# The second expert stage: two gate banks, ranks in three operations, and a second layer in three fp32r products whose operands ACT and Pool round

## The edit

The second layer's weights are split once into an fp32r high and low part (ACT and Pool), and each chunk's activations likewise (`round_scaled` on ACT, `take_rest` on Pool); three fp32r products stand where one fp32 product stood, 4 slots behind the first products and not 2. The gates are spread into two PSUM banks in turn; the router's logits move into the bank of the transposes to free one. Sigmoid is taken from PSUM without a copy. A rank is made by a difference, a comparison with 0 or a tiny negative number (which decides ties), and a sum: three operations in place of five. The copy of `ps_y` stands before, not behind, the SiLU of its slot, and the slots of the pieces of routing and norm are moved.

```diff
-SLOTS_2 = {"split": (2, 12, 12, 12), "stats": 0, "norm": 0, "turn_x": 0, "route": 1, "score": 2, "turn_y": 4, "stats_y": 5, "rank": 6, "weigh": 11, "turn_gates": 12, "norm_y": 12}
+SLOTS_2 = {"split": (2, 12, 12, 12), "turn_x": 0, "route": 2, "score": 3, "turn_y": 6, "stats_y": 7, "rank": 6, "weigh": 9, "turn_gates": 12, "norm_y": 10}
...
-    BEHIND = 2 if gated else 3
+    BEHIND = 4 if gated else 3
...
+            scaled_hi = sb("scaled_hi", [P, 5, TOK], F32R)
+            scaled_lo = sb("scaled_lo", [P, 5, TOK], F32R)
...
-        ps_gate = psum("ps_gate", [P, 1 if gated else 2, TOK])
+        ps_gate = psum("ps_gate", [P, 2, TOK])
...
+            ps_logits = ps_turn[:, 0:BT * E].rearrange("p (t e) -> p t e", t=BT)
+        GR = 2
...
+            def take_rest(b, c):
+                rows = P if c < chunks - 1 else last_rows
+                pool.wait_ge(scaled_rounded, b.counted(chunks, c + 1))
+                pool.tensor_tensor(scaled_lo[0:rows, place(c), :], scaled[0:rows, place(c), :], scaled_hi[0:rows, place(c), :].bitcast(F32), ALU.subtract).then_inc(scaled_rest, 1)
...
+                    if t.i is None and t.c == 0:
+                        pool.wait_ge(out_hi, 1)
+                        pool.tensor_tensor(w_out_lo[:], w_out[:], w_out_hi[:].bitcast(F32), ALU.subtract).then_inc(out_split, 1)
+                    for s in range(2):
+                        if old.there():
+                            take_rest(old, chunks - 2 + s)
+                    for s in range(2, 8):
+                        if cur.there():
+                            take_rest(cur, s - 2)
...
-                    if positive(count := b.counted(SCALED, g)):
+                    if positive(count := b.counted(SCALED, g - 1)):
                         pe.wait_ge(scaled_done, count)
...
-                    pe.matmul(ps_y[:, 0, :], w_out[0:rows, c, :], scaled[0:rows, place(c), :], start=(c == 0), stop=(c == chunks - 1)).then_inc(second_done, 1)
+                    pe.wait_ge(scaled_rest, b.counted(chunks, c + 1))
+                    pe.matmul(ps_y[:, 0, :], w_out_hi[0:rows, c, :], scaled_hi[0:rows, place(c), :], start=(c == 0), stop=False)
+                    pe.matmul(ps_y[:, 0, :], w_out_lo[0:rows, c, :], scaled_hi[0:rows, place(c), :], start=False, stop=False)
+                    pe.matmul(ps_y[:, 0, :], w_out_hi[0:rows, c, :], scaled_lo[0:rows, place(c), :], start=False, stop=(c == chunks - 1)).then_inc(second_done, 1)
...
+            def round_scaled(b, c):
+                rows = P if c < chunks - 1 else last_rows
+                if c == gates:
+                    act.wait_ge(mixed_done, b.counted(chunks, c + 1))
+                else:
+                    act.wait_ge(scaled_done, b.counted(SCALED, c + 1))
+                if positive(count := b.counted(chunks, place_used(c) + 1)):
+                    act.wait_ge(second_done, count)
+                act.activation(scaled_hi[0:rows, place(c), :], scaled[0:rows, place(c), :], ACT.Copy).then_inc(scaled_rounded, 1)
...
+                if gated and t.i is None and t.c == 0:
+                    act.wait_ge(second_loaded, 16)
+                    act.activation(w_out_hi[:], w_out[:], ACT.Copy).then_inc(out_hi, 1)
                 for s in range(chunks):
-                    if cur.there():
-                        activate(cur, s)
...
                     if gated and s == BEHIND and old.there():
                         act.wait_ge(second_done, old.counted(chunks, chunks))
...
                         act.activation(y_t[:], ps_y[:, 0, :], ACT.Copy).then_inc(y_copied, 1)
+                    if cur.there():
+                        activate(cur, s)
...
+                    if gated and s < 2 and old.there():
+                        round_scaled(old, chunks - 2 + s)
+                    if gated and s >= 2 and cur.there():
+                        round_scaled(cur, s - 2)
...
-                        act.wait_ge(to_score, new.counted(1, 1))
-                        act.activation(shifted[:], logits[:], ACT.Sigmoid).then_inc(score_done, 1)
+                        act.wait_ge(routed, new.counted(1, 1))
...
+                        act.activation(shifted[:], ps_logits, ACT.Sigmoid).then_inc(score_done, 1)
...
                 if 0 in parts:
                     dve.wait_ge(chained, links.made())
-                    dve.tensor_tensor(gt, others, own, ALU.is_gt).then_inc(chained, 1)
+                    dve.tensor_tensor(gt, others, own, ALU.subtract).then_inc(chained, 1)
                     links.next()
                 if 1 in parts:
-                    dve.tensor_tensor(eq, others, own, ALU.is_equal).then_inc(chained, 1)
+                    dve.wait_ge(chained, links.made())
+                    dve.tensor_tensor(gt, gt, ties, ALU.is_gt).then_inc(chained, 1)
                     links.next()
                 if 2 in parts:
-                    dve.wait_ge(chained, links.made())
-                    dve.tensor_tensor(eq, eq, before[:, 0:n, 0:n].unsqueeze(1).to_broadcast(shape), ALU.mult).then_inc(chained, 1)
-                    links.next()
-                if 3 in parts:
-                    dve.wait_ge(chained, links.made())
-                    dve.tensor_tensor(gt, gt, eq, ALU.add).then_inc(chained, 1)
-                    links.next()
-                if 4 in parts:
                     dve.wait_ge(chained, links.made())
                     dve.tensor_reduce(out, gt, AX.X, ALU.add).then_inc(chained, 1)
...
-                dve.tensor_tensor(scaled[:, place(c), :], mixed[:, place(c), :], ps_gate[:, 0, :], ALU.mult).then_inc(scaled_done, 1)
+                if positive(count := b.counted(chunks, place_used(c) + 1)):
+                    dve.wait_ge(scaled_rest, count)
+                dve.tensor_tensor(scaled[:, place(c), :], mixed[:, place(c), :], ps_gate[:, c % GR, :], ALU.mult).then_inc(scaled_done, 1)
```

More of the change, by code:

```diff
@@ L36 @@
 MASKED = -1e30
+TIE = -1.2e-38
 VCOLS = 40 * H
@@ L1195, in expert_stage @@
     per_gate = chunks // E if not gated else 1
-    CHAIN = 27 if gated else 13
+    CHAIN = 23 if gated else 13
     SCALED = gates if gated else chunks
@@ L1227, in expert_stage @@
             scaled = sb("scaled", [P, 5, TOK])
+            scaled_hi = sb("scaled_hi", [P, 5, TOK], F32R)
+            scaled_lo = sb("scaled_lo", [P, 5, TOK], F32R)
             mixed = sb("mixed", [P, 4, TOK])
             y_t = sb("y_t", [P, TOK])
-        else:
-            w_out_hi = sb("w_out_hi", [P, chunks, D], F32R)
-            w_out_lo = sb("w_out_lo", [P, chunks, D], F32R)
+        w_out_hi = sb("w_out_hi", [P, chunks, D], F32R)
+        w_out_lo = sb("w_out_lo", [P, chunks, D], F32R)
+        if not gated:
             hidden_hi = sb("hidden_hi", [P, HR, TOK], F32R)
@@ L1263, in expert_stage @@
         greater = sb("greater", [P, BT, E, E])
-        equal = sb("equal", [P, BT, E, E])
         rank = sb("rank", [P, BT, E])
@@ L1277, in expert_stage @@
         ps_h = psum("ps_h", [P, 2 * NW, TOK])
-        ps_gate = psum("ps_gate", [P, 1 if gated else 2, TOK])
+        ps_gate = psum("ps_gate", [P, 2, TOK])
         ps_y = psum("ps_y", [P, 1 if gated else 2, TOK])
         ps_turn = psum("ps_turn", [P, TOK])
-        ps_logits = psum("ps_logits", [P, BT, E])
-        GR = 1 if gated else 2
+        if not gated:
+            ps_logits = psum("ps_logits", [P, BT, E])
+        else:
+            ps_logits = ps_turn[:, 0:BT * E].rearrange("p (t e) -> p t e", t=BT)
+        GR = 2
         sel_loaded, loaded_first, loaded, cleared = sem("sel_loaded"), sem("loaded_first"), sem("loaded"), sem("cleared")
@@ L1308, in expert_stage @@
         res_ready, out_rstd = sem("res_ready"), sem("out_rstd")
+        scaled_rounded, scaled_rest, out_hi, out_split = sem("scaled_rounded"), sem("scaled_rest"), sem("out_hi"), sem("out_split")
         block = ctx.enter_context(nc.Block())
@@ L1384, in step @@
                     pool.tensor_tensor(weight[:], base[:], shifted[:], ALU.pow).then_inc(score_done, 1)
+                if gated:
+                    cur, old = t.back(1), t.back(2)
+                    if t.i is None and t.c == 0:
[7 more added lines that the diff above has]
+                            take_rest(cur, s - 2)
                 b = t.back(2)
@@ L1391, in step @@
                     pool.tensor_tensor(rstd[:, 1], var_eps[:, 1], neg_half[:], ALU.pow).then_inc(out_rstd, 1)
+                if gated:
+                    for s in range(8, chunks):
+                        if cur.there():
+                            take_rest(cur, s - 2)
             run_turns(pool, step, first, NB, NB + 2, BRING)
@@ L1435, in second_product @@
                         if b.i is None and b.c == 0:
[L1436 to L1440, removed]
+                            pe.wait_ge(out_split, 1)
+                    pe.wait_ge(scaled_rest, b.counted(chunks, c + 1))
                     rows = P if c < chunks - 1 else last_rows
```

(59 more changed lines are left out.)

## The program it belongs to

```python
def _route(x, gate_w, gate_bias):
    logits = jnp.einsum('nh,eh->ne', x.astype(jnp.float32), gate_w)
    scores = jax.nn.sigmoid(logits)
    sb = scores + gate_bias
    gs = sb.reshape(n, G, E // G)
    group_scores = jnp.sum(jax.lax.top_k(gs, 2)[0], axis=-1)
    _, gidx = jax.lax.top_k(group_scores, TOPK_G)
    ...
    masked = jnp.where(emask > 0, sb, -jnp.inf)
    _, tidx = jax.lax.top_k(masked, TOPK)
    w = jnp.take_along_axis(scores, tidx, axis=1)
    w = w / (jnp.sum(w, axis=-1, keepdims=True) + 1e-20)
    return (tidx, w * SCALE)
...
g = jnp.einsum('nh,eih->nei', x, w1)
u = jnp.einsum('nh,eih->nei', x, w3)
hact = jax.nn.silu(g) * u * combine[:, :, None]
y = jnp.einsum('nei,ehi->nh', hact, w2)
shared = jnp.einsum('ni,hi->nh', jax.nn.silu(x @ ws1.T) * (x @ ws3.T), ws2)
return (y + shared).reshape(b, s, h)
...
x = _layernorm(x + _L1_ffn_ref(x, ...), axis=-1)
```

## The kernel as it stood

| | us |
|---|---|
| median of 3 runs | 1663.69 (1661.57 to 1664.89) |
| profiled execution, own time | 1667.06 |
| its span | 1665.4 |
| the stage: first transposes of its x, end of the span | 1325.5, 1665.4 |
| start of the router products of five batches | 1427.94, 1466.42, 1506.59, 1545.74, 1585.92 |
| 1395 to 1432 (37.0): busy PE, DVE, ACT, Pool | 34.35, 30.16, 11.25, 1.02 |
| 1541 to 1578 (37.0): busy PE, DVE, ACT, Pool | 32.92, 27.26, 11.45, 1.01 |

### Its profile

One profiled execution on the slowest core, in us unless ns is written; L12 is line 12 of the kernel. 1 busy time (PEld: TensorE's weight loads), 2 busy tenths in 40 slices (PEclk: granted clock), 3 DMA queues, 4 the chain that ended last, 5 costly groups with the idle time before them and its releaser, 6 DMA issues. The chain is left out here.

```text
span 1665.4 us, 31030 instructions
## 1 busy us (share of the span) xinstructions
PE 1371.1 (82%) x9378; PEld 994.9 (60%) x9441; DVE 1192.8 (72%) x2853; ACT 810.6 (49%) x1510; POOL 568.7 (34%) x925
## 2 busy tenths in 40 slices
PE   3899999998988888459995488888889369989897
PEld 2677677676766666337773366666666246555564
DVE  4788888777787778368884476667667177877775
ACT  1566676665554555247774154455445233333331
POOL 5000001145566666534333455565554200000000
PEclk9999999999999999679998799999999679999999
DMA  5333421112211221134443212122210300000000
GB/s 195 101 108 94 127 89 48 46 46 52 55 45 47 57 51 43 34 108 142 142 145 113 63 46 57 37 58 54 54 44 23 113 21 1 19 19 20 19 25 13
DMA packets 113921, 107.16 MB, mean 64 GB/s; under 512 B 21328, under 2 KB 93328, under 8 KB 113552
## 3 DMA queue, kind: packets, MB, share of 16 engines
q1 hardware_dynamic: 105600, 89.89, 19.6%
q0 software_dynamic: 4672, 11.54, 2.3%
q10 hardware_dynamic: 3536, 4.34, 0.8%
HBM read 47.40 MB, written 37.36 MB: 51 GB/s over the span
## 5 line engine op out<-in xcount | busy, mean ns | idle before, releaser
L922 DVE TENSOR_REDUCE ab_neg_max<-ab_ps_max 128x2 f32<-128x512 f32 (+1 forms) x448 | 298.7, 685 | 95.1 <-PE ab_ps_max L657 57.8
L829 ACT ACTIVATE ab_probs<-ab_ps_exp 128x512 f32<-128x512 f32 (+1 forms) x512 | 271.6, 543 | 143.3 <-PE ab_ps_exp L637 71.9
L657 PE MATMUL ab_ps_max<-k_blocks,ab_q_stack 128*128 128x512 f32 x448 | 219.9, 494 | 20.1 <-DMA k_blocks<-ab_k_stack 16.0
L639 PE MATMUL ab_ps_exp<-ab_q_shift,k_blocks 128*128 128x256 f32 x768 | 208.4, 327 | 1.1 <-ACT ab_probs L829 0.8
L922 DVE TENSOR_REDUCE c_neg_max<-c_ps_max 128x2 f32<-128x512 f32 (+1 forms) x192 | 127.6, 686 | 77.4 <-PE c_ps_max L662 54.7
L829 ACT ACTIVATE c_probs<-c_ps_exp 128x384 f32<-128x384 f32 x256 | 121.6, 490 | 83.2 <-PE c_ps_exp L637 80.6
L639 PEld LDWEIGHTS ab_ps_exp<-ab_q_shift,k_blocks 128*128 128x128 f32 x768 | 148.2, 196 | 16.7 <-issue 3.8
L1524 ACT ACTIVATE e_hidden<-e_ps_h 128x512 f32<-128x512 f32 (+1 forms) x104 | 62.1, 597 | 196.5 <-PE e_ps_h L1414 196.4
L657 PEld LDWEIGHTS ab_ps_max<-k_blocks,ab_q_stack 128*128 128x128 f32 x448 | 89.1, 200 | 59.8 <-DVE ab_neg_max L922 33.4
L1391 POOL TENSOR_TENSOR e_rstd<-e_var_eps,e_neg_half 128x4 f32<-128x4 f32 x8 | 8.1, 1010 | 332.0 <-DVE e_var_eps L1601 332.0
L1442 PE MATMUL e_ps_y<-e_scaled,e_w_out 128*128 128x512 f32 (+1 forms) x208 | 106.5, 595 | 8.4 <-ACT e_y_t L1550 8.4
(11 more groups left out here) (330 smaller groups left out, 3500.3 us busy)
## 6 DMA issues: line engine op xcount, KB each, us to landing
routing_slots_x<-ab_zeros SPq DMA_DIRECT2D x64, 284.0 KB, 3.2
e_w_raw<-in_r_weights SPq DMA_DIRECT2D x23, 514.5 KB, 4.1
k_blocks<-ab_k_stack SPq DMA_DIRECT2D x64, 128.0 KB, 2.5
k_blocks<-c_k_stack SPq DMA_DIRECT2D x64, 128.0 KB, 2.6
e_x_in<-routing_slots_x SPq DMA_DIRECT2D x23, 256.0 KB, 2.6
routing_slots_y<-e_y_rows SPq DMA_DIRECT2D x23, 256.0 KB, 2.0
k_blocks<-ab_k_stack SPq DMA_DIRECT2D x128, 32.0 KB, 2.0
after_stage<-ab_y_out SPq DMA_DIRECT2D x32, 128.0 KB
```

What stands on the lines that cost most here:

```text
L639: ins = pe.matmul(bank[:, kt * S:kt * S + S], keys, m.q_shift[:, b.r, G, :], start=(kt == 0), stop=True, skip_group_check=True)
L657: ins = pe.matmul(bank, queries, blocks, start=True, stop=not causal, skip_group_check=True)
L829: act.activation(m.probs[:, h % (2 * WG), 0:b.layer.EW], ps_exp[:, h % 2, 0:b.layer.EW], ACT.Exp, scale=SCALE).then_inc(exp_done, 1)
L922: dve.tensor_reduce(m.neg_max[:, qt, GH * G + heads.start:GH * G + heads.stop], ps_max[:, n % 2, :].rearrange("p (h k) -> p h k", h=nh), A ...
```

## Measured

The edit cost 1.2% of the run time.

The changed kernel takes 1684.68 us (1682.13 to 1687.49) against 1664.29 us for the kernel before: the ratio is 1.0124, with a 95% interval of 1.0102 to 1.0147. It is 20 us slower where 23 us less was forecast.

The account below looks back on a forecast made before the run. PE was taken as the bound of the second expert stage: 2.2 us a step from the products plus 1.3 from waits, 8 x 3.5 = 28 us less, about 5 given back at the ends, so 23 less: 1641 us, 1627 to 1655.

Parts of the forecast that it names:

- The strongest way to the other side: Second expert stage: Pool's subtractions delay DVE, 0.8 us for each of 13, DVE's step some 38, about 1672 us; slower 0.06.
- Pool's 1.30 and 1.59 us for one form: Pool's subtractions: two durations for one form, read as showing that something disturbs them.
- PE is the bound: Second expert stage, 39.5 us a step: three fp32r products, 0.69 us, replace one fp32 product, 0.86; 2.2 us a step less.
- PE's 2.48: Second expert stage: PE's time in us for a slot without waits, 13 of them making 32.3 us.
- Gate banks, y copy and shorter ranks give 1.3 us a step: PE's waits for scaled chunk and y copy, 2.7 us a step; 1.3 counted, since DVE's long slots still stop PE.
- mostly off the path: DVE's routing: two rank operations of 1.22 us and some small ones go, about 3 us a step, mostly without effect.
- The y copy wait goes: Second gate bank and moved y copy take most of PE's waits for scaled chunk and y copy, 2.7 us a step.
- The ends give back 5 us: Stage ends: ACT handles second weights before the first x, some 3 us; last chunk passes ACT, Pool, four products; about 5 lost.
- the shorter rank chain: Start of the stage: it returns part of the some 3 us that ACT spends on the second weights.
- Both ACT and Pool have room: Per step: ACT's 13 copies of 0.6 us and Pool's 13 subtractions of 1.3 to 1.6 us, 17 to 21 us, fit.

## Afterwards

### Why the prediction was wrong

**The main cause of the measured 20 us is Pool's subtraction of each chunk's low part.** It reads and writes SBUF for 1.3 us, and in this time DVE's operations that have two SBUF inputs, or one and a constant, don't get on. With the subtraction cut from 512 columns to 8 and the rest of the code kept (the low part of the activations is then left out), the changed kernel took 1648.9 us and not 1684.7. Part of that could be that PE is released sooner, but two more runs speak against it as the main cause: with a memset between two such small subtractions, so that Pool took longer per chunk than in the changed kernel, the time was still 16.7 us less, 1668.0 us; and the kernel before, with nothing but a subtraction per chunk added whose result nobody uses, took 1696.6 us and not 1663.5. The sum of DVE's lengthened durations was 38.4 us in the changed kernel and 2.4 us with 8 columns, 36.0 us less, and the time fell by 35.8: nearly all of it was on the path. In one step, the stretch from DVE's first multiplication (`mix`) of chunk 4 to that of the last chunk takes 27.5 us (1525.42 to 1552.91) where it takes 22.1 with the second layer in fp32. DVE has the same 59 operations there and pauses for the same 1.3 us; the 5.4 us are five held operations, each about 1.1 us longer.

From the changed kernel without the costly work to the changed kernel as it is, the times add up like this: 1641.6 us with the three products and no rounding or subtraction per chunk on ACT and Pool (1641.5 with one fp32 product, where the split of the second weights is gone too); 1648.9 with ACT's rounding and a subtraction of 8 columns; 1684.7 with the whole subtraction.

The Trainium skill says this in "SBUF — State Buffer", section "Who interferes with whom": DVE and GpSimd share one pair of SBUF ports under an exclusive lock, a DVE instruction with two SBUF inputs contends with a GpSimd instruction that reads SBUF but "not with one that only writes it", and copies, casts and tensor_scalar can take both ports. The runs agree where they show it: beside Pool's subtraction the bias addition took 1.33 us and the maximum of two halves of the logits 1.29 us, while beside a memset of 1.17 us that maximum took 0.19 us; tensor_scalar operations stretched to 1.2 and 1.3 us beside either, and a cast from 0.195 to 1.17 us beside a subtraction. Its rule that the one that issues first keeps the pair is in the traces both ways (DVE 1.34 for 0.23 us, Pool 2.14 for 1.29).

Point by point:

- *The strongest way to the other side: Pool's subtractions hold up DVE's.* This is what happened, and it got 0.06. The step that failed is that the sum of the forecast holds no term for it: I read Pool's 1.30 and 1.59 us for one form as a weak sign and put the collision at nothing. It cost 35.8 us, about 4.7 us a step (41.9 against 37.2 with 8 columns). Where the prediction did price it, it took 0.8 us for each of 13 chunks, 10.4 us a step, which is more than the 4.8 us of stretch a step that was measured, and let most of it vanish in room that DVE was thought to have, for 1672 us, 31 us or 3.9 a step above its forecast. That room was not there: the smaller stretch cost 4.7 us a step. A better estimate was to be had before the result from which DVE operations have SBUF inputs alone, how many stand in a step and how long one Pool operation is; how many of them really meet one (four or five a step here) only the trace showed.
- *PE is the bound, so 0.17 x 13 = 2.2 us a step come off.* The price of the products was right, the bound was not. With DVE itself writing the high part and the same three fp32r products on PE, the step took 36.5 us, against 36.8 with one fp32 product (0.6 us less a batch over all eight), and PE waited 10.9 us for the scaled chunks in place of 4.3. Between chunk 4 and the last, both spend 22.1 us in DVE's order, which is 2.76 us a slot, above PE's 2.48. With the other parts of the change in, DVE was the bound of this larger part of the step.
- *Gate banks, y copy and shorter ranks give 1.3 us a step.* Too small: with them and the second layer in fp32 the step fell from 39.5 to 36.8 us, 2.7 us, as much as the prediction had read from PE's waits before it cut the term to 1.3. Since DVE bounds these slots, its two rank operations less were probably not "mostly off the path" either, but no run shows that alone.
- *The y copy wait goes.* Not with ACT's rounding: PE still waited 5.6 us for it after and 5.5 with the 8-column subtraction, but 1.3 with the second layer in fp32 and 2.0 with the three products and no rounding. Rounding on ACT, with 8 columns on Pool behind it, cost 7.4 us in all.
- *The ends give back 5 us.* They gave back 7.5, 4.1 at the start and 3.4 at the end. Behind the 4.1 lie 7.6 us for the second weights (24.6 against 17.0 us without their split) and a gain of 3.5 from the other parts of the change, by the prediction's argument the shorter rank chain.
- *Both ACT and Pool have room.* True as a share of the step (Pool was busy 17.1 of 37 us in 1468 to 1505), and beside the point: a Pool operation costs what it holds up, not what it takes.

The forecast of 1641 us is what the kernel takes without that work on ACT and Pool, and this is luck: 2.2 and 1.3 us a step were forecast for the products and the rest, where 0.3 and 2.7 were measured.

Which part of the gain is due to the gate banks, the ranks, the copy's place or the slots was not tried apart.

### What to carry to other kernels

Before work that reads SBUF goes to an idle Pool, list the DVE operations of the same stretch that have two SBUF inputs, or one and a constant: each may be held for the length of one Pool operation, however small it is, and this is free only where DVE isn't on the path. Reductions and operations with an input in PSUM were not held. Short DVE operations are the worst partners, since one of 0.2 us can pay 1.1. And when waits are taken away in the same change as work on the bounding engine, ask which engine bounds then: here DVE's fixed order took over, and a saving of 2.2 us a step on PE was worth 0.3 to 0.6.

### What the runs showed of the hardware

- Pool is held by DVE too: an 8-column subtraction that took 0.20 us alone took 1.05 and 1.14 us beside rank operations of DVE of 1.21 us (timeline of Pool in the run with a memset between two such subtractions):

```profile
1521.04 1.05 POOL L1389 TENSOR_TENSOR e_scaled_lo<-e_scaled,e_scaled_hi 128x8 fp32r<-128x8 f32 x1 [1.82 <-ACT e_scaled_hi L1581]
...
1523.27 1.14 POOL L1392 TENSOR_TENSOR e_scaled_lo<-e_scaled,e_scaled_hi 128x8 fp32r<-128x8 f32 x1
```

- Very small operations take part: a tensor_scalar of 4 elements per partition, 0.17 us alone, was held to 1.31 us where it began just ahead of a memset of 1.17 us.
- The granted clock of PE fell to half (1.2 GHz) for 3.4 us three times in the changed kernel's stage (at 1417.7, 1458.7 and 1585.0 us), each time right behind a wait of PE for DVE of 1.6 us. The kernel before kept 2.4 GHz from 1350 to 1660 us. In the changed kernel's timeline, the wait and two products at half:

```profile
1416.58 0.50 PE L1455 MATMUL e_ps_gate<-e_gate_t,e_sel 128*128 128x512 f32 x1 [1.58 <-DVE e_scaled L1786]
...
1418.10 0.63 PE L1439 MATMUL e_ps_h<-e_x_hi,e_w_hi 128*128 128x512 f32 x1
1418.53 0.63 PE L1440 MATMUL e_ps_h<-e_x_lo,e_w_hi 128*128 128x512 f32 x1
```

  A product then costs 0.43 us by the spacing of starts and not 0.23, so the three falls cost 5 us at most, an estimate. The clock also fell twice in each of the runs with 8 columns, with the memset and with DVE itself writing the high part, so it doesn't explain the 20 us.
